# Moving the first scaling to ScalarE and GpSimd, and the output bias to TensorE, in the first stage of a decoder block

## The diff under test

In the first stage ScalarE, not VectorE, takes the output product out of its bank, by a plain copy. The output bias is added by TensorE: at the start VectorE and ScalarE split the bias row into a rounded (high) part and the remainder (low), each on one partition of `bias_parts`, and a product with a 2 x 128 block of ones opens each output bank with them. The first normalisation is no longer done by two fused operations on VectorE: GpSimd computes the reciprocal deviation and the shift (first_shift), ScalarE applies both (normalised, at the end of slot t + 4), GpSimd multiplies by gamma (scaled), and VectorE adds x + beta with one addition. norm_b, shifts, norm_c, the transposition and the query stand one slot later than before, and so do the score pieces. GpSimd's list of steps has the new ones between the old. The first half chunk of x and w_in count on one semaphore.

```diff
--- before.py
+++ after.py
@@ -64,12 +64,18 @@
         rows = mem["x1"]
         decay = sb("decay", [P, 3, DK])
         bB = sb("bB", [P, DK])
+        bias_parts = sb("bias_parts", [2, D], F32R)
+        bias_high = sb("bias_high", [2, D], F32R)
+        bias_low = sb("bias_low", [2, D])
+        bias_sign = sb("bias_sign", [2, 2])
+        bias_ones = sb("bias_ones", [2, P], F32R)
         stats = sb("stats", [P, 4, 2, 6])
         mv = sb("mv", [P, 2, TILES, 2])
         ve = sb("ve", [P, 2, TILES])
         rstd = sb("rstd", [P, 2, TILES])
         mhalf = sb("mhalf", [P, 4])
         shift = sb("shift", [P, TILES])
+        shift1 = sb("shift1", [P, TILES])
         x1Tb = w_in[:, :, :].rearrange("p k (a n) -> p a k n", n=P)
         x1T, mxp, nm, wq, mask = mem["x1T"], mem["mxp"], mem["nm"], mem["wq"], mem["mask"]
         Q_hi, Q_lo = mem["Q_hi"][0], mem["Q_lo"][0]
@@ -78,7 +84,7 @@
 
         d_x = [sem(f"d_xT{c}") for c in range(4)]
         d_win, d_rows = sem("d_win"), sem("d_rows")
-        d_x0, d_cols = sem("d_x0"), sem("d_cols")
+        d_cols = sem("d_cols")
         d_ident = sem("d_ident")
         d_ctx, d_ctx2, d_wv = sem("d_ctx"), sem("d_ctx2"), sem("d_wv")
         d_xring = [sem(f"d_xring{i}") for i in range(2)]
@@ -87,15 +93,15 @@
         prep = sem("prep")
         a_exp = sem("a_exp")
         p_in, a_u, v_scan = sem("p_in"), sem("a_u"), sem("v_scan")
-        p_out, v_z = sem("p_out"), sem("v_z")
+        p_out, a_z = sem("p_out"), sem("a_z")
         v_link = sem("v_link")
         v_mv1, v_mv2 = sem("v_mv1"), sem("v_mv2")
-        g_const, g_link, g_xb, g_rstd1, g_rstd2 = sem("g_const"), sem("g_link"), sem("g_xb"), sem("g_rstd1"), sem("g_rstd2")
+        g_const, g_link, g_rstd1, g_rstd2 = sem("g_const"), sem("g_link"), sem("g_rstd1"), sem("g_rstd2")
         v_b = sem("v_b")
         p_k, a_khi, v_klo = sem("p_k"), sem("a_khi"), sem("v_klo")
         p_v, a_v = sem("p_v"), sem("a_v")
         p_t, a_t = sem("p_t"), sem("a_t")
-        g_x1b = sem("g_x1b")
+        g_x1b, g_y, a_y = sem("g_x1b"), sem("g_y"), sem("a_y")
         v_shift2, a_x1 = sem("v_shift2"), sem("a_x1")
         p_q0, a_q0, v_q0 = sem("p_q0"), sem("a_q0"), sem("v_q0")
         p_mx0, v_mx0, v_nm0 = sem("p_mx0"), sem("v_mx0"), sem("v_nm0")
@@ -107,13 +113,14 @@
         kv = ([("k", n) for n in range(4)] + [("v", n) for n in range(8)] + [("k", n) for n in range(4, 8)]
               + [u for n in range(8, KT) for u in (("k", n), ("v", n))] + [("k", n) for n in range(KT, 16)])
         PIECES = TILE_U * len(KC)
+        QUERY_AT = 17
         THREE_FROM = 24
         FOUR_FROM = 20
 
         def piece_bank(n):
             return banks[2 + (n + 1) % 2] if n < FOUR_FROM else banks[(6, 7, 3, 2)[n % 4]]
 
-        def slots(out=None, key=None, val=None, norm_b=None, shifts=None, norm_c=None, tr=None, query=None, piece=None,
+        def slots(out=None, key=None, val=None, norm_b=None, shifts=None, norm_c=None, tr=None, scale=None, query=None, piece=None,
                   low=None):
 
 
@@ -124,22 +131,23 @@
             pieces = iter(range(PIECES))
             for t in range(len(kv) + 4):
                 do(out, t, TILES)
-                if t == 16:
+                if t == QUERY_AT:
                     do(query, 0, 1)
-                do(norm_b, t - 5, TILES)
-                if t % 4 == 1:
-                    do(shifts, (t - 9) // 4, G)
-                do(norm_c, t - 10, TILES)
-                do(tr, t - 12, TILES)
-                if t > 16:
+                do(norm_b, t - 6, TILES)
+                if t % 4 == 2:
+                    do(shifts, (t - 10) // 4, G)
+                do(norm_c, t - 11, TILES)
+                do(tr, t - 13, TILES)
+                if t > QUERY_AT:
                     do(piece, next(pieces, -1), PIECES)
                 if t < len(kv):
                     kind, u = kv[t]
                     do(key if kind == "k" else val, u, 16)
-                if t > 16:
+                if t > QUERY_AT:
                     do(piece, next(pieces, -1), PIECES)
                 if t < len(kv) and kv[t][0] == "k":
                     do(low, kv[t][1], 16)
+                do(scale, t - 4, TILES)
                 if t >= THREE_FROM:
                     do(piece, next(pieces, -1), PIECES)
 
@@ -199,7 +207,6 @@
             pool.wait_ge(g_const, 6)
             pool.memset(mem["ones_r"][:].bitcast(F32), 1.0).then_inc(g_const, 1)
             pool.wait_ge(g_const, 7)
-            pool.wait_ge(d_rows, 80)
             links = [0]
 
             def link(ins):
@@ -207,12 +214,18 @@
                 ins.then_inc(g_link, 1)
                 pool.wait_ge(g_link, links[0])
 
+            link(pool.memset(bias_ones[:].bitcast(F32), 1.0))
+            link(pool.memset(bias_sign[:, 0:1], -1.0))
+            link(pool.memset(bias_sign[:, 1:2], 1.0))
+            link(pool.memset(bias_sign[0:1, 0:1], 1.0))
+            link(pool.memset(bias_sign[0:1, 1:2], 0.0))
+            pool.wait_ge(d_rows, 80)
+
             def xb(g):
 
                 pool.wait_ge(d_xring[g % 2], 16 * (g // 2 + 1))
                 for t in range(4):
-                    ins = pool.tensor_tensor(xring[:, g % 2, t], xring[:, g % 2, t], rows[:, 2, :], ALU.add)
-                    ins.then_inc(g_xb, 1)
+                    pool.tensor_tensor(xring[:, g % 2, t], xring[:, g % 2, t], rows[:, 2, :], ALU.add)
 
             def inverse(n, g, ready, done):
 
@@ -220,6 +233,21 @@
                 link(pool.tensor_scalar(ve[:, n, 4 * g:4 * g + 4], mv[:, n, 4 * g:4 * g + 4, 1], EPS, None, ALU.add))
                 pool.tensor_tensor(rstd[:, n, 4 * g:4 * g + 4], ve[:, n, 4 * g:4 * g + 4], mhalf[:], ALU.pow
                                    ).then_inc(done, 1)
+
+            def first_shift(g):
+
+                tiles = slice(4 * g, 4 * g + 4)
+                pool.wait_ge(v_mv1, 4 * (g + 1))
+                link(pool.tensor_scalar(ve[:, 0, tiles], mv[:, 0, tiles, 1], EPS, None, ALU.add))
+                link(pool.tensor_scalar(shift1[:, tiles], mv[:, 0, tiles, 0], -1.0, None, ALU.mult))
+                link(pool.tensor_tensor(rstd[:, 0, tiles], ve[:, 0, tiles], mhalf[:], ALU.pow))
+                pool.tensor_tensor(shift1[:, tiles], shift1[:, tiles], rstd[:, 0, tiles], ALU.mult).then_inc(g_rstd1, 1)
+
+            def scaled(half):
+
+                for t in range(2 * half, 2 * half + 2):
+                    pool.wait_ge(a_y, t + 1)
+                    pool.tensor_tensor(z[:, t], z[:, t], rows[:, 1, :], ALU.mult).then_inc(g_y, 1)
 
             def x1b(g):
 
@@ -229,19 +257,18 @@
                     ins = pool.tensor_tensor(z[:, t, :], z[:, t, :], rows[:, 3, :], ALU.add)
                 ins.then_inc(g_x1b, 1)
 
-            def first(g):
-                inverse(0, g, v_mv1, g_rstd1)
-
             def second(g):
                 inverse(1, g, v_mv2, g_rstd2)
 
 
-            for step, g in ((xb, 0), (xb, 1), (first, 0), (first, 1), (second, 0), (xb, 2), (first, 2), (second, 1),
-                            (xb, 3), (first, 3), (x1b, 0), (second, 2), (x1b, 1), (second, 3), (x1b, 2), (x1b, 3)):
+            for step, g in ((xb, 0), (xb, 1), (first_shift, 0), (scaled, 0), (scaled, 1), (first_shift, 1), (scaled, 2),
+                            (second, 0), (scaled, 3), (xb, 2), (first_shift, 2), (scaled, 4), (second, 1), (scaled, 5),
+                            (xb, 3), (first_shift, 3), (scaled, 6), (second, 2), (scaled, 7), (x1b, 0), (second, 3),
+                            (x1b, 1), (x1b, 2), (x1b, 3)):
                 step(g)
 
         def scalar_part(act):
-            act.dma_start(xT[:, 0, 0:512], io["xT"].rearrange("(k p) n -> p k n", p=P)[:, 0, 0:512]).then_inc(d_x0, 16)
+            act.dma_start(xT[:, 0, 0:512], io["xT"].rearrange("(k p) n -> p k n", p=P)[:, 0, 0:512]).then_inc(d_win, 16)
             act.dma_start(cols[:], io["cols"]).then_inc(d_cols, 16)
             act.wait_ge(d_cols, 16)
             act.activation(decay[:, 0], cols[:, 1], ACT.Exp).then_inc(a_exp, 1)
@@ -251,6 +278,13 @@
                 act.wait_ge(p_in, n + 1)
                 act.activation(state[:, e, c * 512:(c + 1) * 512], banks[n % 2][:], ACT.Identity,
                                bias=bB[:, e:e + 1], scale=cols[:, 2, e:e + 1]).then_inc(a_u, 1)
+
+            act.wait_ge(d_rows, 80)
+            act.activation(bias_high[:], rows[0:2, 0, :], ACT.Copy).then_inc(a_exp, 1)
+
+            def copy_out(t):
+                act.wait_ge(p_out, t + 1)
+                act.activation(z[:, t], banks[2 + t % 2][:, 0:D], ACT.Copy).then_inc(a_z, 1)
 
             def key_high(n):
                 p, j = kunits[n]
@@ -278,6 +312,14 @@
                 act.dma_start(io["x1T"].rearrange("(k p) n -> p k n", p=P)[:, :, t * P:(t + 1) * P],
                               x1Tb[:, t % 2]).then_inc(d_x1T[t % 2], 16)
 
+            def normalised(t):
+
+                if t % 4 == 0:
+                    act.wait_ge(a_z, t + 4)
```

(41 more changed lines are left out.)

## The program it belongs to

```python
h = x @ W_in.T + b_in
decay = exp(-softplus(log_A))
s[t] = s[t-1] * decay + B_p * h[t]              # along the 2048 rows
out = (C_p * s) @ W_out.T + b_out
a = (out - mean(out)) * rsqrt(var(out) + 1e-5) * gamma + beta
x1 = layernorm(x + a)
...
q, k, v = x1 @ Wq, context @ Wk, context @ Wv    # 8 heads of 64
x2 = layernorm(x1 + softmax(q k^T / 8) v @ Wo + bo)
...
```

## Baseline

| | us |
|---|---|
| median of 3 runs (lowest, highest) | 858.43 (857.59, 858.68) |
| the profiled execution's own time | 858.52 |
| its span in the trace | 856.7 |

### One profiled run, no edit

How to read it: one execution, slowest core, us unless ns; L and a number is a source line. 1 busy time by engine, 2 the same in 40 slices (tenths; PEclk the granted TensorE clock), 3 DMA queues, 4 the chain that set the end, 5 groups by cost and what they waited for, 6 DMA issues and landing times.

```text
span 856.7 us, 12643 instructions
## 1 busy us (share of the span) xinstructions
PE 833.5 (97%) x4670; PEld 498.6 (58%) x4670; DVE 562.6 (66%) x1149; ACT 423.0 (49%) x574; POOL 562.2 (66%) x366
## 2 busy tenths in 40 slices
PE   8998999999999999999999999999999999999994
PEld 4654655555556555555555555554578898885441
DVE  4798857667657678667677666675776845335553
ACT  3254466556545666544666553666374323423432
POOL 0354299999996999996999996999201063333444
PEclk9999999999999999999999999999999999999997
DMA  8212400100000300000200000105099011574320
GB/s 269 81 49 93 133 23 26 50 1 26 26 1 26 100 1 26 26 1 27 78 22 26 26 2 26 52 24 197 7 291 342 6 56 44 172 272 135 117 77 19
DMA packets 61309, 63.77 MB, mean 74 GB/s; under 512 B 4024, under 2 KB 51904, under 8 KB 61248
## 3 DMA queue, kind: packets, MB, share of 16 engines
q1 hardware_dynamic: 55008, 54.81, 20.3%
q0 software_dynamic: 2688, 6.31, 2.0%
q10 hardware_dynamic: 3552, 1.84, 0.7%
HBM read 44.83 MB, written 19.16 MB: 75 GB/s over the span
## 4 chain that ended last, share of the span: by engine, by line
PE 89%; DVE 7%; issue 1%; ACT 1%; POOL 1%; POOLq 0%; DVEq 0%
PE st L877 22%; PE av L914 22%; PE mx L862 6%; PE bg L1525 5%; PE bu L1525 4%; PE bt L1534 4%; PE bgu L1814 3%; PE misc L836 3%; PE misc L931 2%; PE bank_a L399 2%; PE bank_a L424 2%; PE bgu L1811 1%; PE br L1534 1%; PE misc L946 1%; PE mx L946 1%; PE by L1814 1%
## 5 line engine op out<-in xcount | busy, mean ns | idle before, releaser
L666 POOL TENSOR_TENSOR accG<-accG,probs 128x1024 f32<-128x1024 f32 (+1 forms) x170 | 404.3, 2378 | 27.2 <-ACT probs L688 10.7
L688 ACT ACTIVATE probs<-st 128x1024 f32<-128x1024 f32 (+1 forms) x208 | 212.7, 1026 | 131.3 <-PE st L877 126.7
L741 DVE TENSOR_REDUCE mxp<-mx 128x1 f32<-128x512 f32 x285 | 186.0, 684 | 9.6 <-PE mx L862 8.6
L914 PE MATMUL av<-probs,V 128*64 128x512 f32 (+1 forms) x832 | 189.1, 597 | 0.8 <-ACT probs L688 0.8
L862 PE MATMUL mx<-K_hi,Q_hi 64*128 64x512 f32 (+1 forms) x405 | 131.5, 367 | 0.0
L914 PEld LDWEIGHTS av<-probs,V 128*64 128x64 f32 (+1 forms) x832 | 57.8, 136 | 111.3 <-issue 94.0
L877 PE MATMUL st<-Q_hi,K_hi 64*128 64x512 f32 (+1 forms) x416 | 117.0, 453 | 1.3 <-ACT probs L688 1.3
L877 PE MATMUL st<-Q_lo,K_hi 64*128 64x512 f32 (+1 forms) x416 | 111.8, 399 | 0.0
L877 PE MATMUL st<-Q_hi,K_lo 64*128 64x512 f32 (+1 forms) x416 | 108.3, 392 | 0.0
L862 PEld LDWEIGHTS mx<-K_hi,Q_hi 64*128 64x128 f32 x405 | 66.4, 185 | 27.1 <-issue 12.2
L877 PE MATMUL st<-M,ones_r 64*128 64x512 f32 (+1 forms) x288 | 81.0, 396 | 0.0
(11 more groups left out here) (266 smaller groups left out, 1413.6 us busy)
## 6 DMA issues: line engine op xcount, KB each, us to landing
seed<-scratch_maxima SPq DMA_DIRECT2D x16, 512.0 KB, 3.8
w_gate_up<-in_gate_up SPq DMA_DIRECT2D x4, 2048.0 KB, 11.6
w_down<-in_down SPq DMA_DIRECT2D x2, 2048.0 KB, 9.1
scratch_sorted_x<-zero SPq DMA_DIRECT2D x6, 514.0 KB, 7.1
xs<-scratch_sorted_x SPq DMA_DIRECT2D x24, 128.5 KB, 2.6
scratch_base<-zero SPq DMA_DIRECT2D x6, 512.0 KB, 9.9
base<-scratch_base SPq DMA_DIRECT2D x24, 128.0 KB, 2.1
xring<-in_x SPq DMA_DIRECT2D x4, 512.0 KB, 8.8
```

Source lines behind the costliest of these rows:

```text
L666: pool.tensor_tensor(total[0:r], so_far[0:r], probs[0:r, place(S, t)], ALU.add).then_inc(g_add, 1)
L688: act.activation(probs[0:r, place(S, t)], st[g % 2][0:r, :], ACT.Exp, scale=DH ** -0.5).then_inc(a_probs, 1)
L741: dve.tensor_reduce(mxp[:, F % 2, h * QT + i, j:j + 1], bank[:, 0:kn], AX.X, ALU.max).then_inc(v_mx, 1)
L914: mm = pe.matmul(av[h * DH:(h + 1) * DH, :], V[0:r, t, (2 * p + h) * DH:(2 * p + h + 1) * DH], probs[0:r, place(S, t), h * QC:(h + 1) * QC ...
```

## Measured

The changed kernel is slower by 15.5 us, 1.8%.

The account below looks back on a forecast made before the run. TensorE paces first; later start, bias products and GpSimd's order move the first score product to about 75 us; with 28 us behind it the stage ends 2.5 to 3.5 us later: 861.3 us, range 855.3 to 865.5.

Parts of the forecast that it names:

- direction: Whole kernel: predicted slower, chance 0.60, against 0.26 faster and 0.14 within 0.2%.
- TensorE paces the stage up to about 60 us, without a wait: First stage: TensorE runs from 20.8 us to the query product at 60.05 us without a wait, then stands for VectorE.
- A bias product costs 0.12 us, 2 us in all: TensorE's path: sixteen bias products of 256 columns, estimated at 0.12 us each from half a float32 pass, add 2 us.
- The first output product starts 1.7 us late: Start of the output products: out_proj(0), begun at 20.79 us before, waits for bias parts behind the last scan, 1.7 us.
- GpSimd's order makes ScalarE stand about 3.5 us twice, the second time right ahead of the query's copies: Groups 2 and 3: first_shift waits behind scaled and xb, a 6.2 us chain in a 2.5 us slot; ScalarE stands 3.5 us.
- The first score product, forecast for 75 us: After ScalarE's second stand: query's copies end near 74 us, not 64; first score product about 75 us, not 65.7.
- VectorE's lighter queue gives back 6 to 7 us from the first score product on: First score product to stage end: lighter VectorE queue removes stalls and slow clock, about 35 us before, 28 after.
- the return: The 6 to 7 us that VectorE's lighter queue gives back between the first score product and the stage's end.

## Afterwards

### Why the prediction was right in direction and far off in size

The prediction was 861.3 us, between 855.3 and 865.5; the kernel took 873.96 us. The direction was right and the size was not: 2.9 us slower were forecast, 15.5 us came. The direction was not luck: with the bias taken off TensorE the kernel was still 5.6 us slower than before.

**The main cause is the output bias on TensorE.** From its first output product to about 60 us TensorE has no wait, so what it is given there delays all that follows. With the 16 bias products and the wait for their operands taken out (the bias is then missing in the result), the changed kernel took 864.13 us, 9.8 us less. Second comes GpSimd's order: with only two of its steps moved, 869.83 us, 4.1 us less. With both edits it took 860.51 us, and 2.0 us stay. With all of the change kept, but bias operands of 128 rows, early bias parts and the new order together, it took 861.97 us: 12.0 of the 15.5 us were in these three details.

Step by step:

- *TensorE paces the stage up to about 60 us, without a wait.* Right. So the added products showed in full there: slots 2 to 15 took 41.55 us, 34.77 before.
- *A bias product costs 0.12 us, 2 us in all.* This is the step that failed most. A product cost 0.51 us (slots with a value product were 3.09 us apart, 2.58 before), 8.2 us in all. The price was worked out from columns and passes alone. The operands are 2 rows high, those on both sides 128, and the weight load of the bias product, like the one behind it, started only with its own product. It came 0.76 us after the load ahead. With the same operands filled up to 128 rows by zeros that gap was 0.24 us, the product cost 0.12 us, and the kernel took 869.19 us, 4.8 us less. That the height costs the time is shown by this; through what mechanism isn't. So the price was right for a product of full height and a quarter of the real one. The Trainium skill, in TensorEngine Tiling (Array Packing), Key Properties, states that a change of the tiling mode drains TensorE; the trace doesn't name the mode, but the two heights and the loads that no longer run ahead agree with it. The Trainium skill, in TensorE: Matmul & The Clock Gate, LDWEIGHTS (loading the stationary operand), states that a load of 32 rows takes as long as one of 128. The trace agrees for 2 rows (0.18 us, and 0.19 us for 128): the load wasn't longer, it was no longer hidden.
- *The first output product starts 1.7 us late.* The wait was sized well, its aftermath was left out. TensorE stood 2.65 us, where it had stood 0.92, and then worked at a granted clock of 0.50, the lower level of 1.2 GHz, up to 28 us (0.66 on the mean of 20 to 30 us): four output products took 2.07 us, not 1.10. That cost 2.9 us more (3.9 us up to slot 2, less two bias products). With the parts made ahead of the last scan it stood 1.17 us, the clock stayed at 1.00, and the kernel took 870.37 us, 3.6 us less. The 2.9 us are those of one execution: with the same stand, up to slot 2 it was about 1.7 us in the trace with operands of 128 rows and 1.6 us in the one with GpSimd's new order.
- *GpSimd's order makes ScalarE stand about 3.5 us twice, the second time right ahead of the query's copies.* Right: 3.59 and 4.57 us, with additions of 2.97 us between scaling and shift. TensorE had no wait from the first stand as long as the bias products filled the time; without them it waited 0.71 and 0.78 us. The first score product, forecast for 75 us, came at 83.93 us, as all ahead of it had moved. Of its 18.2 us of delay, 12.0 were there at the start of slot 16. Of the other 6.2 us, 3.6 pass before the query's product, which now stands a slot later (72.09 to 75.66 us, with waits of 1.13 us for K_lo and 0.44 us for the transposition's copy), and 2.5 are the longer way from it to Q_lo (7.96 us, 5.48 before), behind ScalarE's second stand. A value product and a transposition, 1.9 us, now come ahead of the first score product and fill a part of that way.
- *VectorE's lighter queue gives back 6 to 7 us from the first score product on.* Failed. The stretch from there to the stage's last product went from 33.19 to 30.77 us, 2.4 us, and 1.9 of them are the product and transposition that moved ahead of it. It was 30.9 us too with no bias and the better order. TensorE's own work fills most of the stretch (busy 29.7 us before, 28.0 changed), and VectorE's maxima of the score products, 15.6 us, are untouched by the change. VectorE lost only 3.0 us of work here (26.7 to 23.7 us). It lost 12.6 us from the first output product to slot 16, when nobody waited for it. Nor did the slow clock go: it is 0.83 in one stretch of 10 us in both kernels.

Put together, against the forecast of 2.9 us in all: bias products 6.2 us above their price, slow clock 2.9 us, the return some 4 us short. By the traces these make 13 us, where 12.6 were missed; they are terms along one path, and taken out alone each gives back less.

What stays open: why the height of the operands costs TensorE 0.39 us. And of the 2.0 us that remained with no bias and the better order (860.51 us), the runs don't show how much is the later slot of the query and how much the stands of 3.35 and 1.81 us that ScalarE still had. With the early parts 4.6 us were gained up to slot 2 and 3.6 us reached the end: what was lost was lost behind the first score product, where that trace has a clock of 0.66 from 80 to 90 us and the changed kernel 0.83. No run changed that clock alone.

### What to carry to other kernels

Here a small product pushed into a dense stream of full-height products cost what the seams cost, not what its columns cost. Fill its operands up to the height of its neighbours (0.12 us, not 0.51), or leave the addition on an engine that has time; the second wasn't tried here. Read from the stage whether the engine to be relieved is waited for at all: VectorE, the busiest engine of the 40 to 60 us beside TensorE, held nobody up there. When work goes to an in-order engine, ask what stands ahead of it in that queue; moving two additions of four tiles each out of the way was worth 4.1 us, through two other engines.

### What the runs showed of the hardware that was not expected

- The height of an operand block alone makes a product of 256 columns cost 0.51 or 0.12 us in the same place.
- Early in the kernel a stand of TensorE of 2.65 us was followed by a stretch at 0.66 of the clock in the changed kernel; with a stand of 1.17 us at the same place the stretch reads 1.00. Two more runs with a stand of 2.65 and 2.64 us read 0.83: the clock fell there each time, but for a shorter time.
